# The int8 product of a batch in one block of four parts instead of two blocks of two

## The edit

All four parts of the int8 product of batch b-1 stand between the two tiles of batch b. VectorE's four scalings follow the first tile's quantisation, ahead of the making of the next batch's x1, and GpSimd's four adds stand in one run ahead of the low parts of the next x1. Between the second tile of a batch and the first of the next nothing is left on TensorE but the wait of `bank_free`.

```diff
@@ gpsimd
             for b in range(NB):
                 if b >= 1:
-                    add_out(b - 1, 0)
-                    add_out(b - 1, 1)
+                    for mp in range(4):
+                        add_out(b - 1, mp)
                 if b < LAST:
                     for t in range(2 * b + 2, 2 * b + 4):
                         low_of_x1(t, 0)
                         low_of_x1(t, 1)
-                if b >= 1:
-                    add_out(b - 1, 2)
-                    add_out(b - 1, 3)
@@ vector
                 quantise(t)
-                scale_out(b - 1, 0)
-                scale_out(b - 1, 1)
+                for mp in range(4):
+                    scale_out(b - 1, mp)
                 if b < LAST:
                     make_c(b + 1)
...
                 quantise(t + 1)
-                scale_out(b - 1, 2)
-                scale_out(b - 1, 3)
@@ tensor
                 if b < LAST:
                     project_even(b + 1)
-                by_w8(b - 1, 0)
-                by_w8(b - 1, 1)
+                for mp in range(4):
+                    by_w8(b - 1, mp)
                 bank_free(t + 1, 0)
                 product(t + 1, 0, range(0, 2))
...
                 product(t + 1, 1, range(6, KC))
                 lora_b(t + 1, 1)
-                by_w8(b - 1, 2)
-                by_w8(b - 1, 3)
```

## What the kernel has to compute

```python
# _L1_cond_ref: y = x1 @ base_weight.T + base_bias + (x1 @ A.T) @ Bw.T     (per batch an adapter)
# _L1_ffn_ref:
mag = jnp.max(jnp.abs(x), axis=-1, keepdims=True) * CLIP_RATIO
a_s = jnp.where(mag == 0, 1.0, mag / MAX_QINT)
a = jnp.clip(jnp.round(x / a_s), MIN_QINT, MAX_QINT).astype(jnp.int8)
acc = jnp.matmul(a.astype(jnp.int32), weight.T.astype(jnp.int32))
out = acc.astype(jnp.float32) * a_s * weight_scale.T[None, :, :].reshape(1, 1, -1)
...
x = x + _L0_ffn_ref(_L0_cond_ref(x, ...), ...)
x = x + _L1_ffn_ref(_L1_cond_ref(x, ...), ...)
```

## The kernel as it stood

| | |
|---|---|
| time, median of 3 runs | 343.86 us (342.57 to 347.83) |
| the profiled execution | 345.61 us; its span 343.8 us |
| TensorE matmul busy (PE) | 324.6 us, 94% |
| TensorE weight load busy (PEld) | 265.6 us, 77% |
| VectorE busy (DVE) | 145.7 us, 42% |
| ScalarE busy (ACT) | 73.9 us, 22% |
| GpSimd busy (POOL) | 92.2 us, 27% |
| mean granted TensorE clock | 0.978 of full |
| share of TensorE in the chain of waits | 79% |

### Its profile

The page is one execution under the profiler, slowest core; times in us unless marked ns, Lnnn a source line. Parts: engine busy times, 40 slices in busy tenths (PEclk is TensorE's granted clock), DMA queues, the critical chain, the costliest instruction groups (busy, mean ns, idle before and its releaser), DMA issues.

```text
span 343.8 us, 5318 instructions
## 1 busy us (share of the span) xinstructions
PE 324.6 (94%) x2073; PEld 265.6 (77%) x2073; DVE 145.7 (42%) x330; ACT 73.9 (22%) x152; POOL 92.2 (27%) x84
## 2 busy tenths in 40 slices
PE   7889956997999999999999999999999999999994
PEld 7448655866888888888888888888888888888894
DVE  5231645765334181417141724172417241634064
ACT  1002544610412140213011301131112111211010
POOL 3000080140502052205320531153114411441135
PEclk9999986898999999999999999999999999999999
DMA  7999951156151324232423232423241313030314
GB/s 235 348 378 363 376 168 61 23 202 189 23 86 31 122 49 136 49 122 47 127 55 126 46 112 64 132 47 102 67 139 38 107 61 87 15 101 0 92 32 184
DMA packets 32112, 40.77 MB, mean 119 GB/s; under 512 B 18885, under 2 KB 19141, under 8 KB 31960
## 3 DMA queue, kind: packets, MB, share of 16 engines
q1 hardware_dynamic: 14920, 33.88, 30.0%
q10 hardware_dynamic: 17024, 4.46, 6.8%
q0 software_dynamic: 144, 2.10, 1.6%
HBM read 23.85 MB, written 8.39 MB: 94 GB/s over the span
## 4 chain that ended last, share of the span: by engine, by line
PE 79%; DVE 4%; issue 1%; ACT 1%; POOL 1%; POOLq 0%; DVEq 0%; ACTq 0%
PE pY L944 15%; PE pY L946 15%; PE pY L945 15%; PE acc L1001 14%; PE pG L922 2%; PE pG L921 2%; DVE wb_lo L696 2%; PE pY L979 2%; PE acc L944 1%; PE acc L945 1%; PE pG L816 1%; PE acc L946 1%; PE pY L955 1%; PE pT L1017 1%; PE pH L934 1%
## 5 line engine op out<-in xcount | busy, mean ns | idle before, releaser
L944 PE MATMUL pY<-wb_hi,x1h 128*128 128x512 f32 x224 | 91.2, 407 | 0.0
L946 PE MATMUL pY<-wb_hi,x1h 128*128 128x512 f32 x224 | 87.7, 392 | 0.0
L945 PE MATMUL pY<-wb_lo,x1h 128*128 128x512 f32 x224 | 87.4, 390 | 0.0
L353 POOL TENSOR_TENSOR x1h<-xr,x1h 128x512 fp32r<-128x512 f32 x30 | 39.3, 1329 | 103.9 <-ACT x1h L446 103.9
L360 POOL TENSOR_TENSOR xr<-scaled,xr 128x512 f32<-128x512 f32 x28 | 35.7, 1288 | 103.4 <-DVE scaled L744 103.4
L721 DVE TENSOR_REDUCE mag<-pY 128x1 f32<-128x512 f32 x30 | 20.6, 689 | 81.1 <-PE pY L979 81.1
L1001 PE MATMUL acc<-a_t,w_t 128*128 128x256 bf16 x448 | 51.3, 273 | 0.0
L946 PEld LDWEIGHTS pY<-wb_hi,x1h 128*128 128x128 f32 x224 | 42.0, 188 | 9.4
L944 PEld LDWEIGHTS pY<-wb_hi,x1h 128*128 128x128 f32 x224 | 42.1, 188 | 9.2
L1001 PEld LDWEIGHTS acc<-a_t,w_t 128*128 128x128 bf16 x448 | 42.7, 98 | 8.0 <-issue 3.3
L945 PEld LDWEIGHTS pY<-wb_lo,x1h 128*128 128x128 f32 x224 | 42.3, 189 | 7.2
(11 more groups left out here) (171 smaller groups left out, 325.1 us busy)
## 6 DMA issues: line engine op xcount, KB each, us to landing
xr<-in_x_dram SPq DMA_DIRECT2D x16, 512.0 KB, 4.0
out_dram<-xr SPq DMA_DIRECT2D x15, 512.0 KB, 3.1
w_t<-in_W_dram SPq DMA_DIRECT2D x8, 512.0 KB, 10.2
wb_raw<-in_Wb_dram SPq DMA_DIRECT2D x8, 512.0 KB, 12.8
xst<-in_x_dram SPq DMA_DIRECT2D x6, 512.0 KB, 12.0
w_t<-in_W_dram POOLq DMA_DIRECT2D x1, 2048.0 KB, 8.7
lora_r<-b SPq DMA_DIRECT2D x24, 64.0 KB, 2.5
r<-ub SPq DMA_DIRECT2D x21, 64.0 KB, 2.3
```

The costliest lines, as they stand in the source:

```text
L353: nc.gpsimd.tensor_tensor(x1h[:, t % 3, ks, 1, :], xr[(t // 2) % 3][:, t % 2, ks, :], x1h[:, t % 3, ks, 0, :].bitcast(F32), ALU.subtract). ...
L944: nc.tensor.matmul(y_bank(t, half)[:, :], hi, wb_hi[:, k, cols], start=(k == 0), stop=False)
L945: nc.tensor.matmul(y_bank(t, half)[:, :], hi, wb_lo[:, k, cols], start=False, stop=False)
L946: nc.tensor.matmul(y_bank(t, half)[:, :], lo, wb_hi[:, k, cols], start=False, stop=False)
```

## Expected

The prediction took TensorE to set the pace. Boundary stops, tail and fewer changes of matmul kind summed to 14.4 + 1.1 - 0.5 = 15.0 us, and 343.9 + 15.0 = 358.9 us, range 355.5 to 362.

## Measured

The edit cost 7.1% of the run time.

The changed kernel takes 368.42 us (367.83 to 370.31, 4 runs), the kernel before beside it 345.25 us. The ratio is 1.071, 95% interval 1.062 to 1.080: 23 us slower, outside the range of 355.5 to 362.

A forecast was written before the change was run, and what follows sets the result against it.

The forecast's parts named there:

- The stop at a boundary: At six batch boundaries TensorE waits for VectorE to round out the bank: about 14.4 us in all, 13.2 to 15.6.
- Half a microsecond given back for fewer changes between kinds of matmul: On TensorE, fewer changes between the two kinds of matmul may give back 0.5 us.
- The tail: Behind the last tile, its transposed input comes 3.4 us later against TensorE's other work, at about 336.5: some 1.1 us more.
- Nothing new waits in the middle of a batch: Between a batch's two tiles, the third int8 part needs the first scaled, which VectorE manages in time: no added wait.
- The strongest case against a slowdown: At the boundaries, most of the 2.4 us stall covers time TensorE loses anyway: under 1 us each left, about 349 us.

## Afterwards

### Why the prediction was right in its direction and too low in its size

**The main cause.** The int8 product had a second use at the boundary between two batches. There VectorE needs 2.9 us, from the last matmul of a tile, to take the maximum, make the scale and round the first half out of the bank that the next tile overwrites; 3.43 us of int8 matmuls ran in that time. Moved between the two tiles of a batch, they cover nothing there, and TensorE stands still at each of six boundaries. With a third bank in turn, and all else as changed, the kernel fell from 368.4 to 349.9 us and the six waits were gone. With the last batch's order put back as well it took 344.1 us, a ratio of 0.996 to the kernel before. With one part of four left at the boundary, it took 352.1 us.

**The stop at a boundary: right mechanism, too small a size.** The prediction read two stops from the kernel before, 2.6 us at a usual boundary and 2.2 us behind the last tile, and took 2.4 us for each, 14.4 us in all. Every one of the six was 2.7 us, 16.3 in all. The two readings were no spread of one quantity. VectorE joins the two maxima of a row in an operation on 128x1 elements. At every one of the six boundaries GpSimd was at work on the next batch's x1, and it took 0.48 to 0.49 us; behind the last tile, where GpSimd had nothing to do, it took 0.16. The timelines of VectorE and GpSimd in the kernel before, at a boundary and behind the last tile:

```profile
228.98 3.74 POOL L353 TENSOR_TENSOR x1h<-xr,x1h 128x512 fp32r<-128x512 f32 x3 [1.04 <-ACT x1h L446]
229.78 0.49 DVE L724 TENSOR_TENSOR mag<-mag 128x1 f32<-128x1 f32 x1
230.30 0.15 DVE L726 TENSOR_SCALAR a_scale<-mag 128x1 f32<-128x1 f32 x1
...
329.19 0.16 DVE L724 TENSOR_TENSOR mag<-mag 128x1 f32<-128x1 f32 x1
329.39 0.15 DVE L726 TENSOR_SCALAR a_scale<-mag 128x1 f32<-128x1 f32 x1
...
332.05 2.49 POOL L360 TENSOR_TENSOR xr<-scaled,xr 128x512 f32<-128x512 f32 x2 [12.48 <-DVE scaled L744]
```

The row of the usual boundary was the one to multiply by six: 15.6 us, and 16.3 with the slower first interval behind a stop. The Trainium skill, "GPSIMD Engine Reference", section "1. Specifications", says that GpSimd shares its interfaces to SBUF with VectorE, and that VectorE's instructions with two SBUF inputs contend for them. The trace agrees so far: the operation with two inputs took 0.48 to 0.49 beside GpSimd's work and 0.16 without, and the next one, with a single input, 0.15 in both places. No run took GpSimd's work away from a boundary, so this cause fits and was not tested.

**Half a microsecond given back for fewer changes between kinds of matmul: nothing came back here.** The first matmul interval behind a stop was 0.34 us, no less than the 0.31 behind the int8 block in the kernel before, where 0.23 is the pace of the stream; this is in the 2.7 us. Only where the third bank had removed the stops did a little come back: a period of 34.62 us against 34.68 before, 0.4 us in six.

**The tail: the step that failed by the largest factor.** The prediction took the end of the transpose's row (331.88 + 1.25 = 333.13) as the moment at which the last tile's input was complete, found 2.3 us to spare before the matmuls that read it, and forecast a loss of 1.1 us. The row shows only the issuing queue. In the changed kernel the data landed 3.1 us behind the issue, and the matmuls that waited for them started 3.2 us behind it (354.50 to 357.69). In the kernel before that puts their earliest start at about 335.1, so only 0.4 us was to spare and the loss was 3.0 us, of which the changed kernel's trace shows 2.93 as TensorE's wait for the transpose. With three int8 parts between the tiles and one left behind the second tile, where 1.7 us of cover was moved, that account gives 1.3 us: the tail grew by 1.35 us (15.4 us, where 15.76 less 1.71 was the same work before), and TensorE waited 1.0 us for the transpose.

**"Nothing new waits in the middle of a batch": right for six batches, 0.3 us off in the last.** Between the two tiles of a batch, the block of 64 matmuls takes 7.16 us in the others and 7.42 us in the last, as TensorE's timelines of the changed kernel show (start, length, count at the end):

```profile
144.39 7.16 PE L996 MATMUL acc<-a_t,w_t 128*128 128x256 bf16 x64
```

```profile
332.11 7.42 PE L996 MATMUL acc<-a_t,w_t 128*128 128x256 bf16 x64
```

In the last batch no projection for a next one stands ahead of the block, and the third part can start only when the first has been scaled out of its bank, at 335.8, while its turn was at 335.5. This fits; it was not tested by a run.

**Left out altogether: the clock.** The prediction had no term for what a stop does to TensorE's clock. Behind one of the six stops in the profiled execution the granted clock fell to half for about 3.4 us, which cost 1.4 us.

**The sum.** In the two profiled executions: 16.3 us of boundary stops and 0.3 us in the last block, 1.4 us of clock, 3.0 us in the tail, 1.2 us in the start-up, 22.2 us, where 15.0 were forecast. The start-up's 1.2 us lies ahead of all that the change touches. The two terms of wrong size alone would have put the time outside the range: with 16.3 and 3.0 for them, and nothing given back, the prediction's sum is 343.9 + 19.3 = 363.2 us. The forecast was 9.5 us short of 368.4: 7.2 us are the 22.2 less the 15.0, 1.4 us is the time before, whose median came out at 345.25 instead of 343.86, and 1.0 us is the difference between the medians (23.2 us apart) and the two profiled executions. The strongest case against a slowdown, that TensorE loses most of the stall anyway, had no ground: TensorE had no gap at the boundary before, and the full length of each stop appeared in the time.

### What to carry to other kernels

Before work is moved along the busiest engine, ask at the place it leaves what runs on the other engines meanwhile, and measure that chain from the last instruction in front to the first that needs its result; the moved work is free only up to that length, and one more buffer in turn can take its place. Read the chain at every place where it recurs, beside the same neighbours, and do not average a disturbed place with an undisturbed one. For a DMA, count to the landing or to the first reader of the data, and not to the end of the row on the issuing queue.

### What the runs showed of the hardware

A stop of 2.5 us on TensorE was sometimes followed by half the clock and sometimes not, in the same kernel at the same place of the loop: behind one of six stops in the changed kernel (its profiled execution, 367.8 us), behind four of six with TensorE's order as changed and VectorE's and GpSimd's as before (its profiled execution, 374.0 us), and behind none of six where one int8 part of four was left at the boundary and the stop was 0.71 us. In the tail, a stop of 2.94 us was followed by half the clock in the kernel with the third bank, and one of 2.93 us in the changed kernel was not. A fall cost 1.4 to 1.6 us. From the windows of the kernel in which TensorE's order alone was changed, a stop with a fall and one without:

```profile
170.00:172.00 2.00, 1.96 (x5) 1.57 (x6) 2.00 (x5) 1.23 (x2) 1.76 (x3) 0.52 0.12 37
...
209.00:211.00 2.00, 1.98 (x9) 1.61 (x10) 2.00 (x5) 1.23 (x2) 1.77 (x2) 1.00 0.12 35
```

The other engines' busy times are the same in both stretches, and TensorE gets 5 matmuls through in the one and 9 in the other. At the lower level, matmuls of 512 columns in the changed kernel started every 0.43 us, and every 0.23 us at the higher. The Trainium skill, "TensorE: Matmul & The Clock Gate", section "Wait — 56ns, not 53.3ns?", gives 426.7 ns and 215.7 ns from start to start for matmuls of 512 columns back to back at the two levels; the trace agrees at the lower level, and at the higher it has 0.227 us for this float32 stream, so the measurement is what counts here. What decides whether the clock falls behind a stop was not tested.
